# Routed gate and up products of the experts' tiles from high and low parts, with the last shared piece ahead of the tiles

## What was changed

For tiles 1 to 14, `gate_up` takes `product3` in place of the float32 product: 12 fp32r products of 512 columns for 8 float32 passes. Their operands are made for each tile. ACT rounds the expert's weights to the high part (two pieces of 128 x 1024), DVE subtracts it from the weights for the low part. ACT copies the turned rows as the high part, and DVE subtracts it from the same PSUM bank for the low part. Tile 0 stays in plain float32. ACT and DVE read the number of the tile's expert into a register of their own. The parts of odd tiles lie where `xh` and `xl` lay and those of even tiles where the shared weights lay, so all 8 shared pieces now run ahead of the tiles (`BEFORE` is 4). Behind the tiles PE does the second half of the shared down product and 12 small products that nothing reads. Some semaphores of small loads are merged.

```diff
@@ -156,6 +156,14 @@
 
         cursor[0] = at_xh
         shared_raw = sb("shared_raw", [P, 2, K, FI])
+        cursor[0] = at_s
+        even_high, even_low = (sb(n, [P, K, 2 * FI], F32R) for n in ("even_high", "even_low"))
+        assert cursor[0] <= at_c
+        cursor[0] = at_xh
+        odd_high, odd_low = (sb(n, [P, K, 2 * FI], F32R) for n in ("odd_high", "odd_low"))
+        expert_high, expert_low = (even_high, odd_high), (even_low, odd_low)
+        cursor[0] = at_xn
+        rows_high, rows_low = (sb(n, [P, 2, K, P], F32R) for n in ("rows_high", "rows_low"))
 
 
         cursor[0] = at_c
...
@@ -366,9 +375,10 @@
         WORK = {"sums": 0.15, "sparse": 0.75, "heads": 0.62, "residual": 0.62, "statistics": 1.2, "add adjacency": 0.7,
                 "third statistics": 1.2}
 
-        BEFORE = 3
+        BEFORE = 4
         WARM = 10
         FILL = 6
+        GATHER_FILL = 12
 
         SLOPES = [2.0 ** (-0.5 * (i + 1)) for i in range(H0)]
...
@@ -927,13 +937,36 @@
                 wait_past(dve, y_stored[j % 2], 16 * (j // 2))
                 dve.tensor_copy(yb[:, j % 2, :], ps[routed_bank(j)][:, 0:E]).then_inc(y_out, 1)
 
+            def rows_remainder(j):
+                dve.wait_ge(xgT_out, j + 1)
+                dve.tensor_tensor(rows_low[:, j % 2].rearrange("p k r -> p (k r)"), ps[0][:, 0:E],
+                                  rows_high[:, j % 2].rearrange("p k r -> p (k r)").bitcast(F32), ALU.subtract)\
+                    .then_inc(rows_low_out, 1)
+
+            def expert_remainder(j, k, e):
+                dve.wait_ge(expert_high_ready, K * (j - 1) + k + 1)
+                dve.tensor_tensor(expert_low[j % 2][:, k:k + 1, :], gu[:, ds(e, 1), k, :],
+                                  expert_high[j % 2][:, k:k + 1, :].bitcast(F32), ALU.subtract).then_inc(expert_low_ready, 1)
+
+            def tile_of(j):
+                return dve.value_load(tile_expert[0:1, j:j + 1], min_val=0, max_val=NEXP - 1)
+
+            dve.wait_ge(tile_ready, 1)
+            e = tile_of(1)
+            for k in range(K):
+                expert_remainder(1, k, e)
             for j in range(NSLOT + 2):
                 if j < NSLOT:
                     routed_hidden(j)
+                if j + 1 < NSLOT:
+                    rows_remainder(j + 1)
+                if j + 2 < NSLOT:
+                    e = tile_of(j + 2)
+                    expert_remainder(j + 2, 0, e)
                 if j >= 2:
                     routed_out(j - 2)
-            for i in range(FB + BEFORE, 2 * FB):
-                shared_hidden(i)
+                if j + 2 < NSLOT:
+                    expert_remainder(j + 2, 1, e)
             ln3 = Chain(dve, ln3_step)
 
             def add_routed(b):
...
@@ -1278,7 +1311,8 @@
             def turned_rows(j):
                 act.wait_ge(xg_turned, j + 1)
                 wait_past(act, gu_done, j - 1)
-                act.activation(xgT[:, j % 2].rearrange("p k r -> p (k r)"), ps[0][:, 0:E], ACT.Copy).then_inc(xgT_out, 1)
+                rows = rows_high if j else xgT
+                act.activation(rows[:, j % 2].rearrange("p k r -> p (k r)"), ps[0][:, 0:E], ACT.Copy).then_inc(xgT_out, 1)
 
             def routed_gate(j):
                 act.wait_ge(gu_done, j + 1)
...
@@ -1290,16 +1324,31 @@
                 wait_past(act, y_ready, j - 1)
                 act.activation(flat(rhT[:, j % 2]), ps[3 + 4 * (j % 2)][:], ACT.Copy).then_inc(rhT_out, 1)
 
+            def expert_rounded(j, k, e):
+                act.activation(expert_high[j % 2][:, k:k + 1, :], gu[:, ds(e, 1), k, :], ACT.Copy).then_inc(expert_high_ready, 1)
+
+            def tile_of(j):
+                return act.value_load(tile_expert[0:1, j:j + 1], min_val=0, max_val=NEXP - 1)
+
+            act.wait_ge(tile_ready, 1)
+            act.wait_ge(gu_in, 16 * NEXP)
+            act.wait_ge(sgu_ready, 2 * FB)
+            e = tile_of(1)
+            for k in range(K):
+                expert_rounded(1, k, e)
             turned_rows(0)
             for j in range(NSLOT + 1):
                 if j < NSLOT:
                     routed_gate(j)
                 if j + 1 < NSLOT:
                     turned_rows(j + 1)
+                if j + 2 < NSLOT:
+                    e = tile_of(j + 2)
+                    expert_rounded(j + 2, 0, e)
                 if j >= 1:
                     turned_hidden(j - 1)
-            for i in range(FB + BEFORE, 2 * FB):
-                shared_gate(i)
+                if j + 2 < NSLOT:
+                    expert_rounded(j + 2, 1, e)
 
             def weights_high_of_head(h):
                 act.wait_ge(head_in[h], 16)
...
@@ -1652,6 +1701,7 @@
                 if j == 0:
                     pe.wait_ge(slot_ready, 1)
                 wait_past(pe, xgT_out, j)
+                wait_past(pe, rows_low_out, j - 1)
                 for k in range(K):
                     last = pe.transpose(ps[0][:, k * P:(k + 1) * P], xg[:, j % 3, k * P:(k + 1) * P], ident[:])
                 last.then_inc(xg_turned, 1)
...
@@ -1662,16 +1712,27 @@
                 wait_past(pe, rh_ready, j - 1)
                 if j == 1:
                     pe.wait_ge(sdown_added, 2)
-                for bank in range(2):
-                    for k in range(K):
-                        last = pe.matmul(ps[1 + 4 * (j % 2) + bank][:], xgT[:, j % 2, k, :], gu[:, ds(e, 1), k, bank * FI:(bank + 1) * FI],
-                                         start=(k == 0), stop=(k == K - 1))
+                if j == 0:
+                    for bank in range(2):
+                        for k in range(K):
+                            last = pe.matmul(ps[1 + bank][:], xgT[:, 0, k, :], gu[:, ds(e, 1), k, bank * FI:(bank + 1) * FI],
+                                             start=(k == 0), stop=(k == K - 1))
+                else:
+                    pe.wait_ge(rows_low_out, j)
+                    for bank in range(2):
+                        bc = slice(bank * FI, (bank + 1) * FI)
+                        for k in range(K):
+                            pe.wait_ge(expert_low_ready, K * (j - 1) + k + 1)
+                            last = product3(ps[1 + 4 * (j % 2) + bank][:], rows_high[:, j % 2, k, :], rows_low[:, j % 2, k, :],
+                                            expert_high[j % 2][:, k, bc], expert_low[j % 2][:, k, bc], k == 0, k == K - 1)
                 last.then_inc(gu_done, 1)
                 return e
 
             def turn_hidden(j):
                 pe.wait_ge(rh_ready, j + 1)
                 wait_past(pe, rhT_out, j - 1)
+                if j == 0:
+                    pe.wait_ge(sh_ready, 2 * FB)
                 for m in range(FB):
                     last = pe.transpose(ps[3 + 4 * (j % 2)][:, m * P:(m + 1) * P], rh[:, j % 2, m * P:(m + 1) * P], ident[:])
                 last.then_inc(rh_turned, 1)
...
@@ -1684,7 +1745,7 @@
                                      start=(m == 0), stop=(m == FB - 1))
                 last.then_inc(y_ready, 1)
 
-            pe.wait_ge(sh_ready, FB + BEFORE)
+            pe.wait_ge(sh_ready, 2 * FB - 1)
             pe.wait_ge(tile_ready, 1)
             pe.wait_ge(gu_in, 16 * NEXP)
             pe.wait_ge(dn_in, 16 * NEXP)
...
@@ -1712,12 +1771,9 @@
                     if last_m == FB:
                         last.then_inc(sdown_ready, 1)
 
-            shared_up(2 * FB - 1, (0,))
-            pe.wait_ge(y_out, NSLOT - 1)
-            shared_up(2 * FB - 1, (1,))
-            shared_down_parts(0, FB - 1)
-            pe.wait_ge(sh_ready, 2 * FB)
-            shared_down_parts(FB - 1, FB)
+            shared_down_parts(0, FB)
+            for i in range(GATHER_FILL):
+                pe.matmul(ps[0][:, 0:P], ones[:], ident[:], start=True, stop=True)
             pe.wait_ge(y_out, NSLOT)
             transpose_norm(2 * B, 0)
             for i in range(FILL):
```

More of the change, by code:

```diff
@@ L295, in decoder @@
         ln3_step = sem("ln3_step")
-        rw_in, sd_in, dn_in, zeroed = sem("rw_in"), sem("sd_in"), sem("dn_in"), sem("zeroed")
+        vectors_in, sd_in, dn_in, zeroed = sem("vectors_in"), sem("sd_in"), sem("dn_in"), sem("zeroed")
         lgT_out = sem("lgT_out")
@@ L310, in decoder @@
         yg_added = sem("yg_added")
+        expert_high_ready, expert_low_ready, rows_low_out = sem("expert_high_ready"), sem("expert_low_ready"), sem("rows_low_out")
         head_in = [sem(f"head_in{i}") for i in range(2)]
-        slopes_in, nw_in, wo_in, late_in, fb_in = sem("slopes_in"), sem("nw_in"), sem("wo_in"), sem("late_in"), sem("fb_in")
+        wo_in, late_in, fb_in = sem("wo_in"), sem("late_in"), sem("fb_in")
         whi_ready, vhi_ready, v_split = sem("whi_ready"), sem("vhi_ready"), sem("v_split")
@@ L326, in decoder @@
         wo_used = sem("wo_used")
-        fg_in, facol_in = sem("fg_in"), sem("facol_in")
+        rows_in = sem("rows_in")
         ln45_step = sem("ln45_step")
@@ L419, in _ @@
             sp.dma_start(gam[:, 0:1], a["gamma"].broadcast_to([P, 1])).then_inc(small_in, 16)
```

(26 more changed lines are left out.)

## What the kernel has to compute

```python
logits = x @ router_w.T                                   # 1024 tokens, 8 experts
top_vals, top_idx = jax.lax.top_k(logits, 1)
scores = sigmoid(scatter of top_vals into -inf)
xr = x[None, :, :] * scores.T[:, :, None]
gate_up = jnp.einsum('eth,ehf->etf', xr, gate_up_proj)    # 256 -> 2 x 512 for each expert
gate, up = jnp.split(gate_up, 2, axis=-1)
routed = jnp.einsum('etf,efh->eth', up * silu(gate), down_proj)
shared = silu(x @ shared_gate_w) * (x @ shared_up_w) @ shared_down_w
x = x + shared + routed.sum(axis=0)
```

## Where the time went without the edit

| what | before |
|---|---|
| time, median of 3 runs | 683.09 us (682.29 to 683.22) |
| time of the profiled execution | 682.04 us |
| its span in the profile | 680.3 us |
| PE busy | 640.9 us (94%) |
| DVE busy, ACT busy | 317.3 us (47%), 287.8 us (42%) |
| float32 gate and up passes, L1667 | 120 of 618 ns mean, 56.8 us busy |
| SiLU of the gate, L1286 (ACT) | 15 of 597 ns |
| gate times up, L923 (DVE) | 15 of 692 ns |
| row copy, L1281 (ACT), and result copy, L928 (DVE) | 0.38 us, 0.42 us each |
| stretch 210 to 280 us | PE 70.00, ACT 16.43, DVE 13.38 us busy |
| stretch 188 to 210 us | granted clock of PE 0.84 |

### Profiler output for the unedited kernel

How to read it: one execution, slowest core, us unless ns; L and a number is a source line. 1 busy time by engine, 2 the same in 40 slices (tenths; PEclk the granted TensorE clock), 3 DMA queues, 4 the chain that set the end, 5 groups by cost and what they waited for, 6 DMA issues and landing times.

```text
span 680.3 us, 10898 instructions
## 1 busy us (share of the span) xinstructions
PE 640.9 (94%) x3818; PEld 525.2 (77%) x3818; DVE 317.3 (47%) x966; ACT 287.8 (42%) x630; POOL 243.2 (36%) x261
## 2 busy tenths in 40 slices
PE   7968889898969999999999999999999999999996
PEld 5956667676825666788888888889898988899895
DVE  5989988775301111182212221212121222388998
ACT  6478878875312222274233333323323333622340
POOL 7137764521400000155484444443444402331220
PEclk9999999999979999999999999999999999999999
DMA  7350000005921111125201101010100005000001
GB/s 261 145 179 2 2 1 2 1 1 211 368 102 31 47 47 45 33 63 186 63 12 51 39 23 39 23 39 23 39 23 0 0 1 165 6 1 1 1 17 46
DMA packets 25049, 39.80 MB, mean 59 GB/s; under 512 B 3184, under 2 KB 17712, under 8 KB 24880
## 3 DMA queue, kind: packets, MB, share of 16 engines
q1 hardware_dynamic: 24240, 37.17, 16.3%
q0 software_dynamic: 768, 2.10, 1.0%
HBM read 33.23 MB, written 6.03 MB: 58 GB/s over the span
## 4 chain that ended last, share of the span: by engine, by line
PE 65%; DVE 20%; ACT 6%; issue 4%; POOL 3%; DMA 2%; SPq 0%; DVEq 0%; POOLq 0%; ACTq 0%
PE banks L1437 10%; PE banks L1439 9%; PE banks L1438 9%; PE banks L1667 8%; PE banks L1788 4%; PE banks L1777 4%; PE banks L1683 4%; PE banks L1877 2%; PE banks L1789 2%; PE banks L1778 2%; DVE work L751 2%; DVE stats L716 2%; DVE top L748 2%; PE banks L1535 2%; DVE junk L1073 2%
## 5 line engine op out<-in xcount | busy, mean ns | idle before, releaser
L987 DVE TENSOR_TENSOR masked<-banks,decay 128x512 f32<-128x512 f32 x32 | 22.1, 692 | 144.1 <-PE banks L1778 144.1
L654 POOL TENSOR_TENSOR square_sum<-square_sum,squares 128x512 f32<-128x512 f32 x32 | 41.1, 1285 | 127.4 <-ACT squares L1352 127.4
L1437 PE MATMUL banks<-xh,wh 128*128 128x512 f32 (+1 forms) x200 | 80.2, 401 | 0.2 <-DVE xl L735 0.2
L1439 PE MATMUL banks<-xh,wl 128*128 128x512 f32 (+1 forms) x200 | 77.1, 386 | 0.0
L1438 PE MATMUL banks<-xl,wh 128*128 128x512 f32 (+1 forms) x200 | 77.1, 385 | 0.0
L1667 PE MATMUL banks<-gu,xgT 128*128 x120 | 56.8, 618 | 1.8 <-ACT xgT L1281 1.8
L996 DVE SCALAR_TENSOR_TENSOR heads<-gd,banks 128x512 f32 (+1 forms) x32 | 22.0, 688 | 62.7 <-PE banks L1789 62.7
L584 POOL TENSOR_TENSOR qm<-qT,headmask 128x256 f32<-128x256 f32 x64 | 38.6, 617 | 35.5 <-PE banks L1528 33.2
L1352 ACT ACTIVATE squares<-banks 128x512 f32<-128x512 f32 x32 | 19.1, 598 | 64.5 <-DVE heads L996 64.5
L1535 PE MATMUL banks<-ident,pr 128*128 128x128 f32 x192 | 32.4, 278 | 13.1 <-ACT prT L1252 12.3
L1439 PEld LDWEIGHTS banks<-xh,wl 128*128 128x128 f32 x200 | 37.6, 188 | 8.5
(11 more groups left out here) (285 smaller groups left out, 1781.4 us busy)
## 6 DMA issues: line engine op xcount, KB each, us to landing
gu<-in_gu SPq DMA_DIRECT2D x8, 1024.0 KB, 9.3
head_raw<-in_heads SPq DMA_DIRECT2D x16, 384.0 KB, 3.1
dn<-in_dn SPq DMA_DIRECT2D x8, 512.0 KB, 10.6
v_raw<-in_vpairs SPq DMA_DIRECT2D x8, 256.0 KB, 2.6
wo<-in_wo SPq DMA_DIRECT2D x1, 2048.0 KB, 8.2
sorted_in<-zero_row SPq DMA_DIRECT2D x15, 128.0 KB, 4.0
xg<-sorted_in SPq DMA_DIRECT2D x15, 128.0 KB, 2.2
sorted_out<-yb SPq DMA_DIRECT2D x15, 128.0 KB, 1.7
```

Source lines behind the costliest of these rows:

```text
L654: pool.tensor_tensor(square_sum[:, half], square_sum[:, half], squares[:, half], ALU.add)\
L987: dve.tensor_tensor(masked[:, p, :, 0:S], banks[:, 4:6, 0:S], decay[:, ds(h, 1), :].broadcast_to([P, TB, S]), ALU.mult)
L1437: pe.matmul(dst, lh, rh, start=first, stop=False)
L1439: return pe.matmul(dst, ll, rh, start=False, stop=last)
```

## Measured

The edit cost 0.88% of the run time.

The changed kernel took 688.90 us (median of 5 runs, 687.69 to 689.49) against 683.09 us before. The ratio of the runs is 1.0088, with a 95% interval from 1.0065 to 1.0111: it is 0.9% slower, where a gain was forecast. The profiled execution took 689.28 us, with a span of 687.5 us against 680.3.

What follows compares the result with a forecast made beforehand. The prediction took PE to bound the kernel in the tile stage. Its terms, -9.0 (split products) +2.6 (start) -1.4 (half of the clock's share), gave -7.8 us: 675.3 us forecast, between 671.8 and 679.8.

Steps and rivals of the forecast that it cites:

- PE bounds the stage, and split products are shorter: Tile stage: PE sets the 5.82 us tile; twelve fp32r products take about 2.8 us for 3.43, saving 9.0 us over 14 tiles.
- The splitting hides behind PE: Split tiles: ACT works some 3.8 us and DVE some 4.1 us of a 5.2 us tile, so splitting must hide.
- the low part of the rows: Tightest link in a split tile: about 1.9 us with hand-overs against 2.4 us of other PE work; fits narrowly.
- The rival for a slower end: Tile stage: register reads and ACT/DVE alternation stretch a tile past 5.82 us, say to 6.1, giving 687 us; slower had chance 0.07.
- The start: First tiles: two uncovered hand-overs grow about 0.8 us each, and ACT's early weight rounding costs about 1 us; +2.6 in all.
- The clock: Tile 0: the eighth shared piece fills most of PE's idle time; up to 2.8 us may return, half (1.4) counted.
- The tail: Behind the tiles: taking the shared piece away gives little, as the gather waits for the last store, not for PE.

## Afterwards

### Why the prediction was wrong

The main cause of the slowdown is that the splitting on DVE delays a result copy, and that SyncE's order of a store and a load passes this delay on to PE. The load of a tile's rows stood behind the store of an older tile's result, and the change made that result late: DVE copied it only after a weight remainder, which waits for ACT's rounding, which waits for the rows. A tile thereby took 6.49 us in place of 5.82, and PE waited 13.0 us in 11 tiles for rows whose buffer had long been free. With the load issued one store earlier and nothing else altered, the changed kernel took 675.9 us in place of 688.9, and PE was busy for all of a 52 us stretch of the tile stage.

- **PE bounds the stage, and split products are shorter.** That PE bounds the stage was right for the kernel before (busy 65.00 of 65 us) and wrong for the changed one (53.14 of 65). The saving on PE was right in size. Twelve fp32r products take 2.74 us where eight float32 passes took 3.43, and where PE is not kept waiting a split tile takes 5.13 us, against the 5.2 that the prediction worked with.
- **The splitting hides behind PE.** This is the step that failed: the splitting was to cost PE no time, and PE waited 13.0 us. The work itself was judged well: a rounding costs ACT 1.06 us and a remainder DVE 1.22 us, against 1.1 and 1.3, and with the early load DVE and ACT are busy for 37.87 and 33.60 us of a stretch in which PE is busy for all 52. But the prediction only asked whether the engines have room and whether the low part of the rows comes in time. It did not follow what else hangs on DVE's order: the copy of the down product's result, the store behind the copy, the load behind the store. A copy that is 1 us late costs nothing by itself, as the kernel with the early load shows, where it is 1.1 us late and PE never waits; behind the late copy stood an input.
- **The load was near its limit before.** This belongs to the same failed step. The prediction took all of the 0.64 us that a split tile saves on PE as gain. In the kernel before, the rows landed at most 0.2 us ahead of their use, and PE's weight loads already waited for them 11 times. With the copy put ahead of both weight remainders on DVE but the load still behind the store, a tile took 5.70 us and the kernel 683.2 us, so most of the saving was lost even without the late copy.
- **The rival for a slower end.** It said that register reads and the alternation of ACT and DVE stretch a tile to about 6.1 us. Both were part of the loop (in the changed kernel ACT stood idle for 0.25 us or more ahead of a rounding, where its register read lies), but through the load, not as a bound of their own: the same work runs at 5.13 us a tile once the load is early. The price of this rival, 687 us, counts 14 tiles of 0.28 us more and leaves out the 1.2 us that the prediction's own terms for the start and the clock add. That it lies near the measured 688.9 us is luck: 11 tiles took 6.49 us and not 6.1, and through another wait. A slower end was given 7 chances in 100, too few for a tile whose input timing had not been looked at.
- **The start.** Right in kind, and somewhat short. Ahead of tiles 1 and 2, where PE has no other work to cover the hand-over through ACT and DVE, the hand-overs grew by 0.89 and 0.95 us, where 0.8 each was forecast. ACT rounded weights ahead of the first row copy, and tile 0 began 1.32 us later, where about 1 was forecast. That is 3.2 us for 2.6.
- **The clock.** Tile 0 had run at a reduced clock after PE had stood idle, and the shared piece moved ahead of it was to fill most of that idle time. PE's idle time between the shared pieces and tile 0's products went only from 4.42 us to 2.99, as the row copy now came later. Tile 0 got 0.86 us back (5.41 us for 6.27), less than the 1.4 that the sum held. That the moved piece did this is not shown: the kernel before with only its loads issued earlier, the piece still behind the tiles and PE idle for 4.34 us, ran tile 0 in 5.37 us.
- **The tail.** That taking the eighth shared piece away from behind the tiles gives little was right: from the end of the last down product to the first turn of the next layer norm it takes 10.85 us for 10.90, because the last store and the gather set it. With the piece moved and no splitting, the kernel took 681.0 us against 682.4 (ratio 0.9946 to 0.9989); there this stretch took 10.88 us, and the gain in the profiled execution lay in tile 0 (5.41 us for 6.27).

With the load out of the way, the time is 675.9 us, and 675.3 had been forecast. Part of this agreement is luck, as errors offset: 14 tiles save 0.69 us each in place of 0.64 (9.7 us for 9.0), against the 3.2 us for 2.6 at the start and the 0.9 us for 1.4 of the clock. What was missing was a wait that the sum did not contain.

### What to carry to other kernels

Before an engine gets more work in a pipelined loop, follow each of its outputs to what waits for it, through the DMA queue's order too: a load that is issued behind a store inherits every delay of the stored result. When the bounding engine is to become faster, look for inputs that land just in time; its own rows show no waiting, but its weight loads may. Issue loads by the buffer that comes free, ahead of stores that wait for results.

### What the runs showed of the hardware

- With two weight roundings, three other activations and a register read, ACT kept a pace of 5.13 us a tile beside DVE's two remainders, once the loads were issued earlier. In the changed kernel itself the register reads show as 0.24 to 0.53 us of ACT's idle time ahead of the first rounding of a tile, and there they lay in the loop that PE waited for; with the early load nearly all of that idle time is gone (0.3 us over 10 tiles).
- Tile 0 ran at a reduced clock in all six kernels, however long PE had stood idle between the shared pieces and tile 0's products. It took 6.27 us after 4.42 us of idle time (the kernel before) and 5.37 after 4.34 (the same with early loads). With the piece moved it took 5.41 after 2.12 (no splitting), 5.41 after 2.99 (the changed kernel), 5.41 after 2.97 (early loads) and 5.12 after 2.98 (the copy ahead). Tile 1 of the kernel before, at the upper level, took 3.71 us. Filling about half of that gap did not bring the upper level back in time.
- Twelve small float32 products behind the shared down product took 2.68 us of PE in the changed kernel, and 1.25 us of idle time followed, until the rows that had been gathered were normalised: they cost nothing there.
